# A transformer block on one core: paired down products with one finishing operation, and set-up sums moved from VectorE to ScalarE

**Trace summary.** How to read it: one execution, slowest core, us unless ns; L and a number is a source line. 1 busy time by engine, 2 the same in 40 slices (tenths; PEclk the granted TensorE clock), 3 DMA queues, 4 the chain that set the end, 5 groups by cost and what they waited for, 6 DMA issues and landing times.

```text
span 909.3 us, 18033 instructions
## 1 busy us (share of the span) xinstructions
PE 846.5 (93%) x6106; PEld 314.4 (35%) x6106; DVE 818.6 (90%) x1487; ACT 711.4 (78%) x1443; POOL 652.6 (72%) x1292
## 2 busy tenths in 40 slices
PE   5989888899999999999999999999999999999998
PEld 2423222233333432343333422343333432332355
DVE  6988898999999999999999999999998999999455
ACT  2118898789888898789878898788988898878943
POOL 1379786688687886788687886788687886636643
PEclk9989999999999999999999999999999999999999
DMA  6500121102220122102220121102220120100010
GB/s 211 163 24 2 36 86 62 30 2 74 68 71 2 60 94 57 27 2 94 71 72 1 60 94 48 37 2 83 83 71 2 60 94 25 37 2 25 1 48 23
DMA packets 43501, 47.91 MB, mean 53 GB/s; under 512 B 5990, under 2 KB 35986, under 8 KB 43410
## 3 DMA queue, kind: packets, MB, share of 16 engines
q1 hardware_dynamic: 43410, 46.76, 16.3%
HBM read 29.45 MB, written 17.30 MB: 51 GB/s over the span
## 4 chain that ended last, share of the span: by engine, by line
PE 57%; ACT 18%; DVE 15%; issue 5%; DMA 2%; POOL 2%; SPq 1%; DVEq 0%; POOLq 0%
PE o_bank L572 16%; ACT probs L739 12%; PE bank L558 9%; DVE row_max L887 9%; PE bank L630 8%; PE bank L578 5%; PE bank L548 5%; PE bank L590 4%; PE bank L639 3%; PE bank L617 2%; PE o_bank L659 2%; DVE stats L903 1%; ACT o_sb L768 1%; ACT x_res L809 1%; PE bank L597 1%
## 5 line engine op out<-in xcount | busy, mean ns | idle before, releaser
L887 DVE TENSOR_REDUCE row_max<-bank 128x1 f32<-128x512 f32 x1024 | 640.1, 682 | 37.6 <-PE bank L558 36.2
L739 ACT ACTIVATE probs<-bank 128x512 f32<-128x512 f32 x1024 | 555.2, 603 | 96.5 <-PE bank L548 91.5
L572 PE MATMUL o_bank<-probs,v_sb 128*17 128x512 f32 x2016 | 265.3, 598 | 1.4 <-ACT o_sb L768 1.4
L548 PE MATMUL bank<-q_stack,k_stack 32*128 32x512 f16 x1024 | 232.2, 384 | 19.2 <-ACT probs L739 10.9
L558 PE MATMUL bank<-k_stack,q_stack 32*128 32x512 f16 x1024 | 209.2, 386 | 16.4 <-DVE row_max L887 5.2
L558 PEld LDWEIGHTS bank<-k_stack,q_stack 32*128 32x128 f16 x1024 | 51.8, 91 | 279.6 <-ACT probs L739 114.0
L1249 POOL TENSOR_TENSOR o_rms<-o_ms,minus_half 128x8 f32<-128x8 f32 x62 | 103.2, 1664 | 4.8
L630 PE MATMUL bank<-x2T,t 128*114 128x512 f16 x384 | 99.1, 388 | 2.1
L548 PEld LDWEIGHTS bank<-q_stack,k_stack 32*128 32x128 f16 x1024 | 60.8, 90 | 71.0 <-ACT probs L739 38.4
L1267 POOL TENSOR_TENSOR gT<-x1n,gT 114x512 f16<-114x512 f32 x48 | 55.5, 1162 | 14.3 <-ACT gT L814 14.3
L630 PEld LDWEIGHTS bank<-x2T,t 128*114 128x114 f16 x384 | 43.8, 130 | 41.5 <-ACT probs L739 8.7
(11 more groups left out here) (155 smaller groups left out, 1010.4 us busy)
## 6 DMA issues: line engine op xcount, KB each, us to landing
q_stack<-stack_q SPq DMA_DIRECT2D x64, 128.0 KB, 2.2
k_stack<-stack_k SPq DMA_DIRECT2D x64, 128.0 KB, 2.4
x_pre<-in_x SPq DMA_DIRECT2D x8, 512.0 KB, 4.0
stack_q<-parts SPq DMA_DIRECT2D x8, 512.0 KB, 2.8
stack_k<-parts SPq DMA_DIRECT2D x8, 512.0 KB, 3.2
x_res<-in_x SPq DMA_DIRECT2D x8, 512.0 KB, 4.1
out<-x SPq DMA_DIRECT2D x7, 512.0 KB, 4.1
stack_q<-parts SPq DMA_DIRECT2D x8, 256.0 KB, 3.5
```

The costliest lines, as they stand in the source:

```text
L548: pe.matmul(bank[:, :], k_stack[rows, q, chunk * P:chunk * P + P], q_stack[rows, q, :], start=True, stop=True).then_inc(st_ready, 1)
L572: mm = pe.matmul(sums[32 * slot:32 * slot + VD + 1, :], v_sb[:, b % 2, c, head, :], probs[:, q % 2, c, slot, :], start=(c == 0), stop=(c = ...
L739: act.activation(probs[:, q % 2, chunk, 2 * pair + j, :], job_bank("ST", 16 * q + n, b)[:, :], ACT.Exp, scale=exp_unit).then_inc(exp_done, 1)
L887: dve.tensor_reduce(row_max[:, q % 2, m // 2, max_slot(m, j):max_slot(m, j) + 1], job_bank("S", 16 * q + 2 * m + j, b)[:, :], AX.X, ALU.ma ...
```

**Old kernel.**

| of the kernel before | us |
|---|---|
| median of 3 runs | 912.11 |
| the profiled execution's own time | 911.23 |
| span of its trace | 909.3 |
| busy TensorE | 846.5 |
| busy VectorE | 818.6 |
| busy ScalarE | 711.4 |
| busy GpSimd | 652.6 |
| chain of waits: TensorE / ScalarE / VectorE | 57% / 18% / 15% |

**Reference program.**

```python
x = x + attn(layernorm(x))      # q, k, v; rotary; 2 softmaxes per head; o1 - lam*o2; rms norm; Wo
x = x + ffn(layernorm(x))

def ternary_quant(w):
    s = jnp.mean(jnp.abs(w))
    return jnp.clip(jnp.round(w / s), -1.0, 1.0) * s    # in value

def ffn(x):                     # HIDDEN = 682, padded to 6 blocks of 114
    g = silu(x @ w1q.T) * (x @ w3q.T)
    return g @ w2q.T            # the "down" product
```

**Patch.** Down products 0 and 1 share one bank, as do 2 and 3, each pair in two halves of 256 columns. They run in slots 1, 3, 5 and 7 in place of 1, 5, 7 and 25, and one finishing operation takes a whole bank, in slots 4 and 8. In the last batch's down products, each tile is still finished by itself. Of the set-up, the absolute sums of w1, w3, w2 and wo are made on ScalarE, one product adds up all five sums, and the fillers behind it change in number. The queries and keys of the first 16 partitions (the first stack) are written to DRAM by transfers of their own, and the first stack's load waits for these alone.

```diff
-    "DN": (1, 5, 7, 25),
-    "finish": (3, 7, 11, 27),
+    "DN": (1, 3, 5, 7),
+    "finish": (4, 8),
...
-    "DN": (4, 5, 6, 11), "finish": (6, 7, 8, 13),          # LAST
+    "DN": (4, 5, 6, 11), "finish": (6, 13),
...
+                x = bank[name, n - 1] if (name, n % 2) == ("DN", 1) else min(places, key=lambda x: free[x])
...
-                if q == 0:
+                if b == 0 and q == 0:
+                    sp.wait_ge(first_written, 64)
+                elif q == (b == 0):
                     sp.wait_ge(scr_written, 64 * b + 64)
...
+            quad = 4 * HD // 2
+            sp.wait_ge(cast_done, 2)
+            write_part(0, 0, 0, quad, first_written)
+            write_part(0, 0, quad)
+            sp.wait_ge(cast_done, 4)
+            write_part(1, 0, 0, quad, first_written)
+            sp.wait_ge(first_rope, 14)
+            write_part(0, 1, 0, quad, first_written)
+            sp.wait_ge(first_rope, 16)
+            write_part(1, 1, 0, quad, first_written)
+            write_part(1, 0, quad)
+            write_part(0, 1, quad)
+            write_part(1, 1, quad)
...
-                d = take_bank(name, n, b)
+                d = job_bank(name, n, b) if name == "DN" and n % 2 else take_bank(name, n, b)
...
-                            mm = pe.matmul(d[:, 0:E], gT[:, part, m, n * P:n * P + P], t2[:, m, :],
+                            mm = pe.matmul(d[:, (n % 2) * E:(n % 2) * E + E], gT[:, part, m, n * P:n * P + P], t2[:, m, :],
...
             pe.wait_ge(wv_summed, 1)
-            pe.matmul(o_bank[:, 3:4], ones[:, :], abs_sums[:, 3:4], start=True, stop=True).then_inc(scale_ready, 1)
+            pe.wait_ge(abs_done, 5)
+            pe.matmul(o_bank[:, 0:5], ones[:, :], abs_sums[:, 0:5], start=True, stop=True).then_inc(scale_ready, 1)
             pe.wait_ge(vo_unit, 1)
-            keep_busy(6)
+            pe.wait_ge(setup, 1)
+            keep_busy(5)
...
-            pe.wait_ge(abs_done, 5)
-            pe.matmul(o_bank[:, 0:5], ones[:, :], abs_sums[:, 0:5], start=True, stop=True).then_inc(scale_ready, 1)
             for m in range(2):
                 scores(0, 0, m)
-            pe.wait_ge(setup, 1)
-            pe.wait_ge(vo_unit, 3)
-            keep_busy(13)
+            keep_busy(6)
...
             for n in range(CASTS):
                 cast_part(0, n)
+                if n == 1:
+                    act.wait_ge(ld_w["w13"], 32)
+                    for w in range(2):
+                        sum_absolute(w13_raw[:, w].rearrange("p c h -> p (c h)"), w, w + 1)
+            act.wait_ge(ld_w["w2"], 16)
+            sum_absolute(w2_raw.rearrange("p m e -> p (m e)"), 2, 3)
+            act.wait_ge(wo_scaled, 2)
+            sum_absolute(wo_raw.rearrange("p c e -> p (c e)"), 4, 4)
...
+            def sum_absolute(weights, n, done):
+                rows, size = weights.shape
+                act.wait_ge(abs_done, done)
+                act.activation(absolute[0:rows, 0:size], weights, ACT.Abs, accum_out=abs_sums[0:rows, n:n + 1]).then_inc(abs_done, 1)
...
-            def finish(b, n):
+            def finish(b, h):
+                dve.wait_ge(down_ready, NT * b + 2 * h + 2)
+                x = x2[:, b % 2, 2 * h:2 * h + 2, :]
+                dve.scalar_tensor_tensor(out=x, in0=job_bank("DN", 2 * h, b)[:, :].rearrange("p (n e) -> p n e", n=2),
+                                         scalar=out_scale[:, 0:1], in1=x, op0=ALU.mult, op1=ALU.add).then_inc(down_used, 1)
```

More of the change, by code:

```diff
@@ L145, in _banks @@
             items += [("ST", 2 * t + j, t + 0.9 + 0.4 * j) for j in range(2)]
-            items += [(name, n, PLAN[READ[name]][n] + 0.5) for name, cat in CATEGORY.items() for n in on(name, t, 0)
+            items += [(name, n, PLAN[READ[name]][n // 2 if name == "DN" else n] + 0.5) for name, cat in CATEGORY.items() for n in on(name, t, 0)
                       if not last or cat != "pre"]
             for name, n, end in items:
-                x = min(range(6 if last and t >= LAST_VALUES[0] - 3 else 7), key=lambda x: free[x])
+                places = range(6 if last and t >= LAST_VALUES[0] - 3 else 7)
+                x = bank[name, n - 1] if (name, n % 2) == ("DN", 1) else min(places, key=lambda x: free[x])
                 bank[name, n] = x
@@ L154, in _banks @@
     after = {("OT", 0): 1, ("AT", 0): 5, ("OT", 1): 2, ("AT", 1): 1, ("OP", 0): 2, ("OP", 1): 3, ("X2T", 0): 4, ("X2T", 1): 1}
-    after |= {("DN", n): (3, 4, 0, 5)[n] for n in range(NT)}
+    after |= {("DN", n): (3, 3, 0, 0)[n] for n in range(NT)}
     after |= {(name, m): 2 + (2 * m + "AB".index(name)) % 3 for name in "AB" for m in range(NB)}
@@ L298, in build @@
         scr_written = sem("scr_written")
+        first_written = sem("first_written")
         stack_loaded = [sem(f"stack_loaded{q}") for q in range(QUADS)]
@@ L374, in released @@
             if name == "DN":
-                return down_used, NT * b + n + 1
+                return down_used, 2 * b + n // 2 + 1
             if (name, n) in PRE_USED:
@@ L418, in load_x, with write_part @@
                 sp.dma_start(dst[:, :, :], x_v[b]).then_inc(done, 16)
-            def write_part(side, part):
+            def write_part(side, part, begin=0, end=P, written=scr_written):
                 rows = scratch[side].rearrange("h (f c a) t -> (h f) c (a t)", c=BLOCK // 2, a=2)
                 first, step, count = (Q_BLOCKS, K_BLOCKS)[side][part]
-                src = parts[:, side, part].rearrange("p a t -> p (a t)")
-                sp.dma_start(rows[:, first:first + step * (count - 1) + 1:step],
-                             src.unsqueeze(1).to_broadcast([P, count, 2 * T])).then_inc(scr_written, 16)
+                src = parts[begin:end, side, part].rearrange("p a t -> p (a t)")
+                sp.dma_start(rows[begin:end, first:first + step * (count - 1) + 1:step],
+                             src.unsqueeze(1).to_broadcast([end - begin, count, 2 * T])).then_inc(written, 16)
             def write_parts(side, b):
@@ L468, in iteration @@
                         for n in range(NT) if i == B + 1 else ():
-                            sp.wait_ge(down_used, NT * (i - 2) + n + 1)
+                            sp.wait_ge(down_used, 2 * (i - 2) + n + 1)
                             sp.dma_start(out_v[i - 2][:, n, :], x2[:, i % 2, n, :]).then_inc(out_stored[i % 2], 16)
                         if i <= B:
-                            sp.wait_ge(down_used, NT * (i - 1))
+                            sp.wait_ge(down_used, 2 * (i - 1))
                             sp.dma_start(out_v[i - 2], x2[:, i % 2, :, :]).then_inc(out_stored[i % 2], 16)
@@ L790, in cast_part @@
                     wait(act, scr_written, 64 * b)
+                    if b == 1:
+                        act.wait_ge(first_written, 64)
                 if b == 0:
@@ L852, in iteration @@
                             g_high(i - 1, n)
+            absolute = attn[:, :, :].rearrange("p n e -> p (n e)").bitcast(BF16)
+            def sum_absolute(weights, n, done):
+                rows, size = weights.shape
+                act.wait_ge(abs_done, done)
+                act.activation(absolute[0:rows, 0:size], weights, ACT.Abs, accum_out=abs_sums[0:rows, n:n + 1]).then_inc(abs_done, 1)
             act.wait_ge(ld_w["qk"], 16)
@@ L994, in last_layer_norm, with finish_tile @@
                                       ALU.subtract, ALU.mult).then_inc(ln_out[1], 1)
-            def finish(b, n):
+            def finish(b, h):
[3 more added lines that the diff above has]
+                                         scalar=out_scale[:, 0:1], in1=x, op0=ALU.mult, op1=ALU.add).then_inc(down_used, 1)
+            def finish_tile(b, n):
                 dve.wait_ge(down_ready, NT * b + n + 1)
@@ L1041, in iteration @@
                     if down:
-                        for n in on("finish", t, i):
-                            finish(i - 2, n)
+                        for h in on("finish", t, i) if i <= B else ():
+                            finish(i - 2, h)
+                        if i == B + 1 and t == 0:
+                            for n in range(NT):
+                                finish_tile(i - 2, n)
                     u = t + AHEAD
@@ L1086, in _ @@
                         xh_low(0, c)
[L1088 to L1092, removed]
             dve.wait_ge(ld_w["rope"], 16)
@@ L1116, in _ @@
             dve.wait_ge(ld_w["vo"], 32)
-            dve.tensor_reduce(abs_sums[:, 3:4], wv_raw.rearrange("p c e -> p (c e)"), AX.X, ALU.add,
-                              apply_absolute_value=True).then_inc(wv_summed, 1)
             for c in range(EC):
@@ L1121, in _ @@
                                   ALU.mult).then_inc(wo_scaled, 1)
[L1122 to L1135, removed]
+            dve.tensor_reduce(abs_sums[:, 3:4], wv_raw.rearrange("p c e -> p (c e)"), AX.X, ALU.add,
+                              apply_absolute_value=True).then_inc(wv_summed, 1)
```

(13 more changed lines are left out.)

**After the run.** The kernel now needs 1.3% more time.

| | us |
|---|---|
| before, median of 4 executions (909.58 to 913.51) | 911.88 |
| after, median of 4 executions (922.27 to 927.67) | 924.09 |
| ratio, 95% interval | 1.013, 1.0106 to 1.0155 |
| after, the profiled execution's own time / span | 924.93 / 922.9 |

What follows compares the result with a forecast made beforehand. TensorE, VectorE and ScalarE were to take turns on the chain of waits, behind a serial set-up. From 912.1 us, 1.7 for set-up and 1.9 for steady state were taken off: 908.5 us, range 902.5 to 914.5.

Steps and rivals of the forecast that it cites:

- The last down product leaves slot 25, where its 1.31 us lay on the chain.: Steady state, slot 25: moving this product away takes its 1.31 us off the chain of waits.
- One enters slot 3: Steady state, slot 3: a down product joins where maxima set the pace; 0.3 us won per batch overall, 1.9 us in all.
- the rival: Slots 0 to 8: 1.31 us in slot 3 wholly on the chain, 918.3 us; slower by over 0.5% given 0.12.
- 0.5 us of VectorE per batch: Steady state: four finishing operations of 471 ns become two of about 680 ns, saving 0.5 us, partly on the chain.
- The first scores then start about 0.95 us before 36.74.: Set-up: with the first stack's load at about 35 us, the first score products start about 0.95 us earlier.
- The 0.76 us gap between the first four row maxima and the next eighteen: Set-up: with six filler products in place of thirteen, this 0.76 us gap before the eighteen maxima goes.
- the 1.7 us counted for the set-up half: Set-up: first scores about 0.95 us earlier and a 0.76 us gap before the eighteen maxima gone, together 1.7 us.
- the one known dip: Set-up: the lower clock behind the stall at the first transposed maxima, which was to stay; no size given.
- The strongest way to the other side: Slots 0 to 8: slot 3's 1.31 us on the chain in six batches, 918.3 us; over 0.5% slower given 0.12.

**Why the prediction was wrong.**

The forecast was 908.5 us, in a range of 902.5 to 914.5, 3.6 less than before; measured were 924.1 us, 12.2 more than before.

**What caused the 12.2 us.** Mainly TensorE's clock. In the profiled executions, 13.6 us apart, about 8 us lie in three places where TensorE runs at half clock and the kernel before doesn't (3.9 us of them in iteration 7, where the missing work in slot 25 brings the fall, and 4.1 us in iteration 0 and at the head of iteration 1, where the cause is open); 3.7 us are lost in iterations 2 to 7 where a fourth down product was put among the first slots; 1.9 us are the late start, from two transpositions that got one bank. The same split shows without a trace: executions of the kernel before whose mean granted clock happened to be 0.983 took 917.0 to 918.5 us, some 6 us above its median of 911.9, and the changed kernel at 0.983 took 922.3, some 4 us above that. Its four executions had 0.976 to 0.983, those of before mostly 0.994.

**"The last down product leaves slot 25, where its 1.31 us lay on the chain."** This step failed, and twice over. The chain showed the product there, but VectorE's residual, statistics and maxima were just as long beside it: in the kernel after, the value product behind it comes at the same distance from the maxima as before, and TensorE waits 0.66 us. So almost nothing was won, 0.05 us per iteration. And in iteration 7, the last with attention, the product kept TensorE busy where there is little else. With it out of the way the clock went to half for 13.6 us and the iteration lost 3.9 us. The kernel before with ten of that product's twelve matmuls left out, and nothing else, showed the same 0.86 us wait, about 10 us of half clock, and lost 3.3 us between slots 24 and 32; over twelve executions it took 914.4 us against 912.0, a ratio of 1.0027 whose interval (0.9995 to 1.0060) still touches 1.

**"One enters slot 3", with a net win of 0.3 us per batch counted for the whole steady state.** The sign was wrong. Slots 0 to 16 lost 0.6 to 0.8 us in each of six iterations. The chain was misread: the row maxima that were said to set the pace end at 472.0 us, where slot 3 begins (471.9), and from 472.1 on the chain of the kernel before is TensorE's. With four down products in slots 1, 3, 5 and 7 but banks and finishing operations of their own, the loss without a clock fall was about the same, 0.72 and 0.70 us; with the pairs kept and the slots put back it was 0.06 and 0.26 us, though that kernel lost more elsewhere and took 933.8 us in all. That TensorE has little slack there had been said, but it was put into the rival and not into the sum.

**"0.5 us of VectorE per batch" from two finishing operations for four.** They took 747 ns each, not the 680 of the estimate, so 1.88 less 1.49 is 0.4 us. No stage ended earlier by it: VectorE is busy 6.5 us less in all and idles 20 us more.

**"The first scores then start about 0.95 us before 36.74."** Mis-sized, in the set-up half (the absolute sums on ScalarE and the first stack of queries and keys written by itself). With that half alone they started at 36.81 us, before at 36.74. The reason had been named, the first stack's load queues behind the other quarters' writes, but the load was put at about 35 us. It was issued at 32.80 and landed at 36.77, behind a write that landed at 35.50; its scores began 4.0 us after its issue, where the median of such loads, from issue to landing, is 2.4. The Trainium skill, "DMA: Bandwidth & Descriptors", section "Queues, rings and completion order", says that on one DMA engine the descriptors of a ring are taken in ring order, and all of these transfers are issued by SyncE; the trace is in line with it, since the load was issued 0.96 us earlier and landed 0.08 us later than before. The 0.76 us gap between the first four row maxima and the next eighteen did go, as forecast. In place of the 1.7 us counted for the set-up half, no gain shows: at equal mean clock the kernel with it alone takes nearly what the kernel before takes, and its median was 914.2 us against 911.0.

**What was left out.** The prediction took the bank numbers of untouched jobs as given. They come from a replay of all slots that gives each job the bank that is free first, so 270 of 302 changed, and the first two transpositions got the same bank: the query products began at 17.37 us for 15.32. With the old numbers put back ahead of iteration 0 they began at 15.27, and the kernel took 919.0 us; about 2 us of its 5 us gain are the bank, the rest goes with a higher mean clock. The prediction also took the clock as fixed outside the one known dip. The strongest way to the other side, 918.3 us, put 1.31 us per batch on the chain by the crowded slots, 7.9 us; that is the right sign and the mechanism of a third of the loss, and it measured about half that size, 3.7 us.

Still open are the falls of the clock in iteration 0 and at the head of iteration 1, 4.1 of the 13.6 us between the profiled executions. No down product runs there, so of the change only the set-up, the later start and the bank numbers can reach them, and no run takes these apart: with the old bank numbers ahead of iteration 0 and the start back in time, half-clock stretches of 6.8 us stand at 132 and 163 us all the same. Between 95 and 180 us none of the three profiled kernels with the old slots and bank table has such a stretch, and each of the five with moved slots has one to three. But it is one profiled execution of each, and executions of the kernel before whose mean clock was as low as 0.978 must have falls of their own.

The fall from 136 us comes behind a late load: TensorE waited 2.38 us for a stack of keys where it had waited 0.64, behind a write of 256 KB that took 5.1 us to land for 3.5. From 131 to 133 us the trace shows only some 30 GB/s and less, where in the kernel before some 370 GB/s go on until shortly before the landing, and a 16 KB transfer on the instruction queue falls into the write (at 128.87 us, 1.3 us behind the first of its two issues). The three profiled kernels with both halves of the change show the same (4.7 to 5.1 us); in the five others that transfer starts within 0.2 us of the first issue, and the write takes 3.5 to 3.9 us. That the one delays the other is a reading of these eight traces and not isolated.

**What to carry to other kernels.**

A piece of work on the chain of waits is worth its length only if no other engine is as long beside it: before counting it, take it out in mind and look at what the next instruction would wait for then. TensorE's work in a thin place is worth keeping, or replacing by fillers, since what it saves can come back as a stretch at half clock; that fillers would do as well was not tried here. And where a table of buffers is worked out from the schedule, compare the tables of before and after, for jobs that the change doesn't touch and for the places where jobs run closer together than in the steady state.

**What the runs showed of the hardware.**

- TensorE's clock went to its lower level after short waits, not only after long ones. In the kernel after, waits of 0.86, 0.50 and 0.47 us, in a stretch where TensorE was still busy 4.14 and 3.98 of 5 us, came before 13.6 us at half clock. The kernel before was busy 3.96 and 4.03 of 5 us in the two windows behind its down product, with waits of up to 0.69 us, and kept its clock.
- The clock makes up most of the spread of one kernel. 36 executions of the kernel before took 908.3 to 921.6 us, and mean granted clocks from 0.998 down to 0.978 go with the times almost one to one: about 0.65 us for each 0.001. The Trainium skill, "TensorE: Matmul & The Clock Gate", section "Part 1: The HAM clock gate (the "warmup" mystery)", says that the judging of activity isn't tied to the kernel's start, so that the same kernel can see its clock change at different places. These spreads agree, and so does one stretch that both profiled executions share: TensorE waited 0.24 and then 1.44 us for exponentials, up to 101.06 us in the kernel before, which kept its clock, and up to 102.04 us in the kernel after, whose clock then was at half for 3.4 us.
- A fall can be nearly regular all the same: with the down products in slots 1, 3, 5 and 7 and banks of their own, 3.4 us of half clock came at the same slots of four iterations in a row.
